# One load per 128-row slice of the weights, gate and up ahead of down, and waits attached to instructions

**Profiler page.** The page is one execution under the profiler, slowest core; times in us unless marked ns, Lnnn a source line. Parts: engine busy times, 40 slices in busy tenths (PEclk is TensorE's granted clock), DMA queues, the critical chain, the costliest instruction groups (busy, mean ns, idle before and its releaser), DMA issues.

```text
span 2536.0 us, 44630 instructions; the slowest of 8 cores (2511.6 to 2536.0 us)
## 1 busy us (share of the span) xinstructions
PE 2163.4 (85%) x16400; PEld 1189.5 (47%) x16400; DVE 943.1 (37%) x2115; ACT 814.0 (32%) x1988; POOL 436.2 (17%) x546
## 2 busy tenths in 40 slices
PE   2999999899389993999939899899893999939999
PEld 2555555555144441444425555555551444414444
DVE  1555555554222220222215555545541222202222
ACT  1544544554121220221224544544541212202221
POOL 0432432432200000000003323323332000000000
PEclk9778777778589996999967787787785999969999
DMA  9000000000720008100090000000007100090001
GB/s 159 10 18 18 10 18 18 10 18 2 110 41 1 1 1 139 36 34 34 35 165 17 11 18 18 10 18 18 10 2 124 26 1 1 1 149 26 34 34 42
DMA packets 28627, 91.07 MB, mean 36 GB/s; under 512 B 1664, under 2 KB 1792, under 8 KB 28416
## 3 DMA queue, kind: packets, MB, share of 16 engines
q0 software_dynamic: 18912, 54.53, 13.3%
q1 hardware_dynamic: 9504, 33.69, 4.0%
HBM read 125.96 MB, written 16.78 MB: 56 GB/s over the span
## 4 chain that ended last, share of the span: by engine, by line
PE 82%; DMA 11%; issue 2%; ACT 2%; DVE 2%; POOL 0%; ACTq 0%; DVEq 0%; POOLq 0%
PE P L467 13%; PE P L460 13%; PE P L507 13%; PE P L385 9%; DMA wu_sb<-wu 7%; PE P L276 7%; PE P L430 6%; PE P L231 6%; PE P L240 5%; PE P L410 4%; PE P L301 4%; DMA wq_sb<-wq 4%; PE P L492 2%; DVE negmax L249 2%; ACT eprobs L255 2%
## 5 line engine op out<-in xcount | busy, mean ns | idle before, releaser
L460 PE MATMUL P<-wg_sb,xnfm 128*128 128x512 bf16 x1536 | 592.4, 386 | 96.1 <-DMA wg_sb<-wg 96.1
L467 PE MATMUL P<-wu_sb,xnfm 128*128 128x512 bf16 x1536 | 591.8, 385 | 72.5 <-DMA wu_sb<-wu 72.5
L268 POOL TENSOR_TENSOR mprobs<-eprobs,recip 128x384 bf16<-128x384 bf16 x512 | 412.4, 827 | 881.5 <-DVE recip L261 687.4
L478 DVE TENSOR_SCALAR usb<-P 128x512 bf16<-128x512 f32 x192 | 132.7, 691 | 845.8 <-PE P L492 645.5
L474 ACT ACTIVATE gsb<-P 128x512 bf16<-128x512 f32 x192 | 114.8, 598 | 901.4 <-PE P L460 901.4
L255 ACT ACTIVATE eprobs<-P,negmax 128x384 bf16<-128x384 f32 x512 | 293.1, 577 | 241.2 <-DVE negmax L249 232.7
L507 PE MATMUL P<-wd_sb,hfm 128*128 128x512 bf16 x1536 | 362.2, 379 | 0.0
L460 PEld LDWEIGHTS P<-wg_sb,xnfm 128*128 128x128 bf16 x1536 | 151.9, 99 | 284.8 <-issue 109.6
L385 PE MATMUL P<-xnfm,wq_sb 128*128 128x128 bf16 x4096 | 238.8, 221 | 48.1 <-DMA wq_sb<-wq 46.9
L467 PEld LDWEIGHTS P<-wu_sb,xnfm 128*128 128x128 bf16 x1536 | 152.2, 99 | 261.9 <-issue 86.5
L249 DVE TENSOR_REDUCE negmax<-P 128x1 f32<-128x384 f32 x512 | 259.7, 548 | 23.7 <-PE P L240 23.7
(11 more groups left out here) (47 smaller groups left out, 1482.3 us busy)
## 6 DMA issues: line engine op xcount, KB each, us to landing
xbuf<-x SPq DMA_DIRECT2D x32, 512.0 KB, 3.8
y<-yout SPq DMA_DIRECT2D x32, 512.0 KB, 2.6
wq_sb<-wq POOLq DMA_DIRECT2D x4, 3072.0 KB, 37.9
wg_sb<-wg POOLq DMA_DIRECT2D x8, 1536.0 KB, 25.1
wu_sb<-wu POOLq DMA_DIRECT2D x8, 1536.0 KB, 33.7
wd_sb<-wd POOLq DMA_DIRECT2D x8, 1536.0 KB, 40.2
wo_sb<-wo POOLq DMA_DIRECT2D x2, 2048.0 KB, 57.8
mk_sb<-masks SPq DMA_DIRECT2D x1, 96.0 KB, 3.3
```

Source lines behind the costliest of these rows:

```text
L268: add("g", (lambda pj, ea, rb: lambda e: e.tensor_tensor(out=mprobs[:, pj, :], in0=ea, in1=rb, op=ALU.mult))(pj, ea, rb), reads=(f"ep{pj}" ...
L460: add("t", (lambda d, nb, ti, gb: lambda e: e.matmul(P[gb][:, :], xnfm[:, d, ti * 128:(ti + 1) * 128], wg_sb[:, d, nb * 512:(nb + 1) * 512 ...
L467: add("t", (lambda d, nb, ti, ub: lambda e: e.matmul(P[ub][:, :], xnfm[:, d, ti * 128:(ti + 1) * 128], wu_sb[:, d, nb * 512:(nb + 1) * 512 ...
```

**Starting point.**

| | us |
|---|---|
| Median of two timed runs | 2585.5 (2539.76 and 2631.24) |
| The profiled execution | 2537.53 |
| Its span, slowest core | 2536.0 |
| TensorE busy | 2163.4 (85%) |
| VectorE (DVE) busy | 943.1 (37%) |
| ScalarE (ACT) busy | 814.0 (32%) |
| GpSimd (POOL) busy | 436.2 (17%) |

**Computes.**

```python
xn = layernorm(x)                        # x: [4096, 1024] float32
q, k, v = split(xn @ w_qkv)              # 16 heads of 64, q scaled by 64**-0.5
attn = softmax(mask(q @ k.T)) @ v        # query i sees keys i-255 .. i
ffn = (silu(xn @ wg.T) * (xn @ wu.T)) @ wd.T   # hidden 3072; int32 weights times 1/127
y = x + attn @ w_out + ffn
```

**Patch.** The load of every weight matrix is split into one transfer for each 128-row slice. The transfers of a group add to one semaphore, and a fence makes readers of any slice in the group wait for all of them. The QKV weights keep two groups of four slices; the output weights keep one. Gate and up go from two groups of four slices to four groups of two, and all of them are issued ahead of the two groups of down weights. Before a slice is overwritten, only the readers of that slice are waited for. In the emitter, the last of an instruction's waits is put on the instruction itself where it isn't a DMA; the others stay wait instructions.

```diff
     def load_attn_weights():
         for grp in range(2):
-            keys = _wkeys(W_QKV_OFF + 4 * grp * 6144, 4 * 6144)
-            add("g", (lambda grp: lambda e: e.dma_start(
-                out=wq_sb[:, 4 * grp:4 * grp + 4, :],
...
+            keys = []
+            for d in range(4 * grp, 4 * grp + 4):
+                ks = _wkeys(W_QKV_OFF + d * 6144, 6144)
+                keys += ks
+                add("g", (lambda d: lambda e: e.dma_start(
+                    out=wq_sb[:, d, :], in_=wq_d[d * 128:(d + 1) * 128, :]))(d),
+                    writes=ks, dma=f"dwa{grp}")
             sc.fence_writes(f"dwa{grp}", keys)
...
     def load_ffn_weights(hh):
+        for grp in range(4):
+            kg, ku = [], []
+            for d in range(2 * grp, 2 * grp + 2):
+                ks = _wkeys(W_G_OFF + d * 3072, 3072)
+                kg += ks
+                add("g", (lambda d: lambda e: e.dma_start(
+                    out=wg_sb[:, d, :],
+                    in_=wg_d[d * 128:(d + 1) * 128,
+                             hh * 1536:(hh + 1) * 1536]))(d),
+                    writes=ks, dma=f"dwg{grp}")
+                ks = _wkeys(W_U_OFF + d * 3072, 3072)
+                ku += ks
+                add("g", (lambda d: lambda e: e.dma_start(
+                    out=wu_sb[:, d, :],
...
+                    writes=ks, dma=f"dwu{grp}")
+            sc.fence_writes(f"dwg{grp}", kg)
+            sc.fence_writes(f"dwu{grp}", ku)
         for grp in range(2):
...
+            kd = []
+            for c in range(6 * grp, 6 * grp + 6):
+                ks = _wkeys(W_D_OFF + c * 2048, 2048)
+                kd += ks
+                add("g", (lambda c: lambda e: e.dma_start(
+                    out=wd_sb[:, c, :],
...
+                    writes=ks, dma=f"dwd{grp}")
             sc.fence_writes(f"dwd{grp}", kd)
...
                 for waits, fn, sem, amt in sc.ops[ename]:
-                    for s_, v_ in waits:
+                    att = waits[-1:] if (waits and amt == 1) else []
+                    for s_, v_ in (waits[:-1] if att else waits):
                         eng.wait_ge(sems[s_], v_)
                     ins = fn(eng)
+                    for s_, v_ in att:
...
+                        ins._wait_ge(sems[s_], v_)
                     ins.then_inc(sems[sem], amt)
```

More of the change, by code:

```diff
@@ L171, in load_attn_weights @@
         for grp in range(2):
-            keys = _wkeys(W_QKV_OFF + 4 * grp * 6144, 4 * 6144)
-            add("g", (lambda grp: lambda e: e.dma_start(
-                out=wq_sb[:, 4 * grp:4 * grp + 4, :],
-                in_=wq_d[4 * grp * 128:(4 * grp + 4) * 128, :].rearrange(
-                    "(d p) n -> p d n", p=128)))(grp),
-                writes=keys, dma=f"dwa{grp}")
-            sc.fence_writes(f"dwa{grp}", keys)
[L179 to L182, removed]
+            keys = []
@@ new lines, in load_attn_weights @@
+            for d in range(4 * grp, 4 * grp + 4):
[4 more added lines that the diff above has]
+                    writes=ks, dma=f"dwa{grp}")
+            sc.fence_writes(f"dwa{grp}", keys)
+        keys = []
+        for hp in range(8):
+            ks = _wkeys(W_OUT_OFF + hp * 2048, 2048)
+            keys += ks
+            add("g", (lambda hp: lambda e: e.dma_start(
+                out=wo_sb[:, hp, :], in_=wo_d[hp * 128:(hp + 1) * 128, :]))(hp),
+                writes=ks, dma="dwo")
@@ L183, in load_attn_weights @@
         sc.fence_writes("dwo", keys)
     def load_ffn_weights(hh):
-        for grp in range(2):
[L187 to L209, removed]
@@ new lines, in load_ffn_weights @@
+        for grp in range(4):
[12 more added lines that the diff above has]
+                    out=wu_sb[:, d, :],
+                    in_=wu_d[d * 128:(d + 1) * 128,
+                             hh * 1536:(hh + 1) * 1536]))(d),
+                    writes=ks, dma=f"dwu{grp}")
+            sc.fence_writes(f"dwg{grp}", kg)
+            sc.fence_writes(f"dwu{grp}", ku)
@@ L210, in load_ffn_weights @@
+        for grp in range(2):
+            kd = []
[4 more added lines that the diff above has]
+                    out=wd_sb[:, c, :],
+                    in_=wd_d[hh * 1536 + c * 128:
+                             hh * 1536 + (c + 1) * 128, :]))(c),
+                    writes=ks, dma=f"dwd{grp}")
             sc.fence_writes(f"dwd{grp}", kd)
@@ L584, in run @@
             def run(eng):
+                from concourse.bass import inst_waits_full
                 for waits, fn, sem, amt in sc.ops[ename]:
-                    for s_, v_ in waits:
+                    att = waits[-1:] if (waits and amt == 1) else []
+                    for s_, v_ in (waits[:-1] if att else waits):
                         eng.wait_ge(sems[s_], v_)
                     ins = fn(eng)
+                    for s_, v_ in att:
+                        if inst_waits_full(ins.ins):
+                            raise RuntimeError("sync header full")
+                        ins._wait_ge(sems[s_], v_)
                     ins.then_inc(sems[sem], amt)
```

**After the run.** The kernel now needs 2.4% less time.

The changed kernel takes 2475.41 us (median of 11 runs) against 2538.44 us (10 runs); the ratio is 0.9758, with a 95% interval of 0.9747 to 0.9769. That is 63 us off. The medians contain a few disturbed runs (up to 2780.96 us); ratios are of undisturbed runs alone. The profiled execution has a span of 2473.6 us, 62.4 less than before.

A forecast was written before the change was run, and what follows sets the result against it. Where the change acts, TensorE was taken as bound by weight traffic, with attention capped by the DVE/ACT loop. Load order 28, earlier starts 5 and attached waits 20 made 53 us off 2,538: some 2,487 us, range 2,410 to 2,535.

The forecast's parts named there:

- 33 us for the loads: FFN weight loads: 28 us from four loads at 7 us each, plus 5 us from earlier starts between halves.
- Order of the loads: At four FFN loads, down weights issued behind gate and up let the last up slice land about 9.3 us earlier.
- a new wait of 3 us for down weights: FFN loads: the second down half lands where it did, near 714 us, and TensorE reaches it some 3 us early.
- earlier issue: Loads between halves start 1 to 3 us earlier because slices are freed one by one: about 5 us in three places.
- less work behind the last landing: FFN gate/up step: waits of two slices leave about 1 us less work after the last up slice lands.
- The attached waits: Attention: 0.21 us gaps at TensorE weight loads taken as separate wait instructions; 0.08 us saved a pair, 256 pairs, 20 us.
- a cap: Attention: the DVE and ACT loop, as long as the 2.75 us pair, limits what the attached waits can save.
- The rival that each small transfer pays its own start-up: FFN loads: a slice takes 3.8 us instead of 2.3, sixteen slices lose 24 us; 2,595 us; chance of over 2% slower 0.05.

**Why the prediction was right, and where its reasons were wrong.**

The total was forecast as 2,487 us, 51 below before (its terms add up to 53, 2,485 us), and measured as 2475.41, 63 below. The main cause has two parts of about the same weight, shown by doing each alone: the load change gives 27 us (2510.95 us against 2538.42), and in it the order of the loads is all of the gain; the attached waits give 33 us (2505.68 us). The forecast had 33 us for the loads and 20 for the waits, so one part was too high and the other too low. That the total came within 12 us is in part luck.

**Order of the loads: right, and too small.** The forecast was that issuing the down weights last brings the last up load 9.3 us forward at each of four loads, less a new wait of 3 us for down weights: 25 us. With the order alone changed, one line, the last up half was used 9.5 us earlier on average (42.5 instead of 52.0 us after the first issue) and the kernel took 2504.49 us, 34 us off. The new wait for down weights was 1.0 us at most there and 2.5 us in all, not 12, which is why the forecast was too low.

**Slices: one effect right, the other with the wrong sign.** The forecast gave 5 us for earlier issue, as a slice is freed by itself, and 1 us a load for less work behind the last landing. The earlier issue came as forecast: with every load sliced in the old order it was 1.3, 2.6 and 1.3 us at the three loads that follow an FFN half. But that kernel gained nothing (ratio 1.0008, interval 0.9997 to 1.0018), since the last up slice was used 0.9 us later after the first issue. In the full load change, with the new order and groups of two slices, it was 3.6 us later than with the order alone (46.1 instead of 42.5 us), and that kernel came out 6 us behind.

**The attached waits: the step that failed.** A pair of heads in attention takes 2.75 us and is worked on by TensorE, DVE, ACT and GpSimd in turn. The forecast took the 0.21 us in which weight loads of TensorE stand behind nothing the profile shows as the price of separate wait instructions, put 0.08 us a pair on it, and had the loop of DVE and ACT down as a cap. It is the other way round. That loop sets the pair: with the waits attached on DVE, ACT and GpSimd only, a pair fell from 2.75 to 2.59 us; attached on TensorE only, it stayed at 2.75. TensorE's gaps kept their size with its waits attached (0.20 us in the changed kernel), so they aren't the price of separate wait instructions. What they are is not shown. A gap of this kind needs no wait at all: in FFN matmuls at a granted clock of 0.50 the weight load stands 0.28 us in the same way with nothing to wait for, and gap and load together are just the 0.43 us from one matmul to the next. With all waits attached the eight pairs of a tile were 1.18 us shorter from first to last maximum (16.56 instead of 17.74 us), 38 us in 32 tiles, of which 33 reached the time.

**What was left out: the clock.** Part of the shorter pairs was given back in the tail of the tile, from the last maximum to the next projections. With TensorE's waits left as they were, pairs 1.13 us shorter in a tile were followed by a tail 1.30 us longer, because the output projection met a granted clock of 0.50 where it had met 0.80; that kernel gained 12 us only. With all attached, the mean tile went from 37.81 to 36.84 us, 0.97 us in each of 32 tiles, 31 us. There one tile in five spent 13.7 us at half clock instead of 17.1; with TensorE's waits left separate the tiles settled at 37.5 us with 17.1 us each. Why they differ in this stays open.

**The rival that each small transfer pays its own start-up** (2,595 us) fell. It would have made sixteen slices 24 us slower than whole loads; slices alone, in the old order, took 0.9 us more a load, and the full load change 3.6 us more than the order alone. The Trainium skill, page "DMA: Bandwidth & Descriptors", section "Anatomy of one DMA — SWDGE (gpsimd) path", has a fixed cost of about 2 us for one transfer, mostly the confirmation at its end; paid one after another for the 17 more transfers that slicing puts up to the last up half, that is 34 us a load, an estimate from that page. The run with slices alone shows 0.9 us, so transfers queued one behind another did not pay this cost one by one here.

On why the steps between DVE and ACT got shorter, the Trainium skill, page "Perfetto Trace Analysis", section "Per-engine timelines", says that a DVE or ACT instruction is pushed into a wait queue with its waits, and the sequencer goes on to decode the next one. That fits a shorter step for a wait carried by the instruction, but no run here shows the cause; the measured size is 0.06 us from maximum to exponential and 0.08 us from there to the reciprocal.

**What to carry to other kernels.**

Where several loads are queued and one consumer needs all of some of them, put those first: one line here was worth 34 us, and cutting the same loads finer was worth nothing. Before counting a gap at "issue" on a TensorE weight load as the cost of waits, look for the same gap where no wait stands. Find the loop whose steps add up to the period, here DVE and ACT with 2.75 us, since what it takes to pass from one engine to the other counts there in full. When a part at half clock is shortened, check whether the part behind it still meets the full clock, and test the halves of a change together as well as apart.

**What the runs showed of the hardware.**

- Attaching the last wait to the instruction shortened the DVE/ACT loop from 2.75 to 2.57 us for five steps, 0.06 us from maximum to exponentials, 0.08 us from there to the reciprocal, 0.01 or 0.02 us where DVE follows itself.
- Two parts of one change interacted through the clock: 12 us and 7 to 9 us apart, 33 us together. Tiles of the same kernel with the same pairs took 35.87 or 37.34 us, with 13.7 or 17.1 us at half clock.
- Each added transfer by GpSimd brought 16 packets under 512 B: 30 weight transfers became 144 (16, 16, 32, 32 and 48), and such packets went from 1664 to 3488, 1824 = 16 x 114. Its issue took 0.53 to 0.67 us for 384 KB and 0.74 to 0.85 us for 1,536 KB, so a quarter of the bytes needs well over half of the time of an issue.
- With a wait attached to a weight load of TensorE, the profile can put a gap down to DVE or ACT, at the same 0.20 us, that it had put down to "issue" before.
